# Box attention with size waves computed once and the division of p on GpSimd

## What was changed

The size waves sin and cos of 100 (log w_i - log w_j) are written by the addition theorem: sines and cosines of 100 log w are taken once for all boxes in a new step, `box_features`, and each unit multiplies them on TensorE with 64 rows in place of two products of 128 rows. The unit's VectorE chain keeps the two distances alone. The multiplication of p by 1/rsum goes from VectorE to GpSimd. The copy of ctxT's tile is gone, the loop is written out, the geometry product is made one unit earlier in two halves, and the loads are put in another order.

```diff
-    COMPARE, REDUCE = 9, 6
+    COMPARE, REDUCE = 4, 6
-        logs, turns, angles, feats = (sb(n, [P, 4, P]) for n in ("logs", "turns", "angles", "feats"))
-        spread = sb("spread", [P, 4, H, S])
-        loads_first(k, bj, bi, dict(wq=wq, wk=wk, wv=wv, wo=wo, bq=bq, bk=bk, bg=bg, bv=bv, bo=bo, wg=wg_bc))
-        layer_norm(k)
+        spread = sb("spread", [P, 2, H, S])
+        waves_j, sizes = sb("waves_j", [P, 2, 16, S]), sb("sizes", [P, 2, 8, S])
+        logs, turns, angles, feats = (sb(n, [P, 2, P]) for n in ("logs", "turns", "angles", "feats"))
+        with ExitStack() as first:
...
+            box_loads(k, t)
+            box_features(k, t, psF)
+        layer_norm(k, ahead=lambda sp: weight_loads(k, t, sp))
-        def schedule(engine, step):
-            for i in (-2, -1, 0):
-                step(i)
-            with engine.Fori(1, NT - 2) as i:
-                step(i)
-            for i in (NT - 2, NT - 1, NT):
-                step(i)
+        def schedule(step):
+            for i in range(-3, NT + 1):
+                step(i)
...
             @block.gpsimd
-                        nc.gpsimd.tensor_copy(ctx_u[:], ctxT[:, tile_cols(i)]).then_inc(sig("ctx_ready").sem, 1)
+                for i in range(NT):
+                    pool.wait_ge(*sig("inv_ready").got(i + 1))
+                    nc.gpsimd.tensor_tensor(v3(p, H), v3(p, H), cols(rsum), ALU.mult).then_inc(sig("p_ready").sem, 1)

             @block.tensor
+                def relate(j, part):
+                    if part == 0:
+                        pe.wait_ge(*sig("geo_sines").got(j + 1))
+                        pe.wait_ge(*sig("qT_ready").got(j + 1))
+                    for h in range(part * HP // 2, (part + 1) * HP // 2):
+                        for c in range(2):
+                            last = nc.tensor.matmul(psA[:, h * P:(h + 1) * P], spread[:, c, 2 * h:2 * h + 2, :],
+                                                    feats[:, c, :], start=(c == 0), stop=False, skip_group_check=True)
+                        rows, own = slice(h // 4 * S, h // 4 * S + S), h % 4 * 2
+                        last = nc.tensor.matmul(psA[:, h * P:(h + 1) * P],
+                                                sizes[rows, j // 8, own:own + 2, :],
+                                                waves_j[rows, j // 8, 2 * (j % 8):2 * (j % 8) + 2, :],
+                                                start=False, stop=True, skip_group_check=True)
+                    last.then_inc(sig("g_proj").sem, 1)

                 def step(i):
                     if is_unit(i):
-                        pe.wait_ge(*sig("geo_sines").got(i + 1))
+                        pe.wait_ge(*sig("kT_ready").got(i + 1))
                         pe.wait_ge(*sig("qT_ready").got(i + 1))
-                        for h in range(HP):
-                            for c in range(4):
-                                last = nc.tensor.matmul(psA[:, h * P:(h + 1) * P], spread[:, c, 2 * h:2 * h + 2, :],
-                                                        feats[:, c, :], start=(c == 0), stop=(c == 3))
-                        last.then_inc(sig("g_proj").sem, 1)
                         scores(nc, psD, qT, kT, True).then_inc(sig("s_ready").sem, 1)
...
                         last.then_inc(sig("y_ready").sem, 1)
+                    if is_unit(i + 1):
+                        relate(i + 1, 0)
                     if is_unit(i):
                         pe.wait_ge(*sig("p_ready").got(i + 1))
...
                         last.then_inc(sig("p_turned").sem, 1)
+                    if is_unit(i + 1):
+                        relate(i + 1, 1)

             @block.vector
                 def compare(j):
-                    then(nc.vector.tensor_tensor(near, lo, hi, ALU.add), n + 1)
-                    then(nc.vector.tensor_tensor(size, hi, lo, ALU.subtract), n + 2)
-                    then(nc.vector.tensor_scalar(size, size, 1.0, None, ALU.add), n + 3)
-                    then(nc.vector.reciprocal(size, size), n + 4)
-                    then(nc.vector.tensor_tensor(by_seq(size), by_seq(size), of_query(size_i), ALU.mult), n + 5)
-                    then(nc.vector.tensor_tensor(by_seq(near), of_query(sum_i), by_seq(near), ALU.subtract), n + 6)
+                    then(nc.vector.tensor_tensor(by_seq(near), of_query(sum_i), by_seq(near_j[:, :, j * P:(j + 1) * P]),
+                                                 ALU.subtract), n + 1)
...
                 def step(i):
-                    if is_unit(i + 1):
-                        reduce(i + 1)
-                    if is_unit(i + 2):
-                        compare(i + 2)
...
                         add_bias(kT, psB, bk).then_inc(sig("kT_ready").sem, 1)
+                        dve.wait_ge(*sig("q_proj").got(i + 2))
+                        add_bias(qT, psA, bq).then_inc(sig("qT_ready").sem, 1)
...
                         nc.vector.reciprocal(rsum[:], rsum[:]).then_inc(sig("inv_ready").sem, 1)
-                        dve.wait_ge(*sig("inv_ready").got(i + 1))
-                        nc.vector.tensor_tensor(v3(p, H), v3(p, H), cols(rsum), ALU.mult).then_inc(sig("p_ready").sem, 1)
-                    if is_unit(i + 1):
-                        dve.wait_ge(*sig("q_proj").got(i + 2))
-                        add_bias(qT, psA, bq).then_inc(sig("qT_ready").sem, 1)
...
                         nc.vector.tensor_tensor(rows, psC[:, 0:D], rows, ALU.add).then_inc(sig("x_added").sem, 1)
+                    if is_unit(i + 2):
+                        reduce(i + 2)
+                    if is_unit(i + 3):
+                        compare(i + 3)

             @block.scalar
                 def step(i):
-                    if is_unit(i):
-                        for h in range(HP):
-                            last = nc.scalar.activation(g[:, h * P:(h + 1) * P], psA[:, h * P:(h + 1) * P], ACT.Relu,
-                                                        bias=bg[:, h:h + 1])
-                        last.then_inc(sig("g_ready").sem, 1)
-                    if is_unit(i + 2):
-                        nc.scalar.activation(logs[:], logs[:], ACT.Ln).then_inc(sig("geo_lns").sem, 1)
                     if is_unit(i):
                         nc.scalar.activation(p[:], p[:], ACT.Exp, scale=scale).then_inc(sig("p_exp").sem, 1)
-                    if is_unit(i + 1):
-                        nc.scalar.activation(feats[:], angles[:], ACT.Sin).then_inc(sig("geo_sines").sem, 1)
                     if is_unit(i - 1):
                         copy_heads(nc, oT, psC).then_inc(sig("oT_ready").sem, 1)
+                    if is_unit(i + 1):
+                        relu(i + 1, 0)
                     if is_unit(i):
                         nc.scalar.copy(pT[:], psD[:]).then_inc(sig("pT_ready").sem, 1)
+                    if is_unit(i + 1):
+                        relu(i + 1, 1)
+                    if is_unit(i + 2):
+                        nc.scalar.activation(feats[:], angles[:], ACT.Sin).then_inc(sig("geo_sines").sem, 1)
+                    if is_unit(i + 3):
+                        nc.scalar.activation(logs[:], logs[:], ACT.Ln).then_inc(sig("geo_lns").sem, 1)
```

More of the change, by code:

```diff
@@ L35 @@
 LN_EPS = 1e-5
+TWO_PI = 2 * math.pi
+COARSE = 6.28125
+FINE = TWO_PI - COARSE
+MAGIC = 1.5 * 2.0 ** 23
 DEPTH = 6
@@ L130, in layer_norm, with _ @@
         with nc.Block() as block:
+            @block.sync
+            def _(sp):
+                if ahead:
+                    ahead(sp)
             @block.vector
             def _(dve):
+                dve.wait_ge(k.loaded["x"].sem, k.loaded["x"].count)
                 nc.vector.tensor_reduce(mean[:], x[:], AX.X, ALU.add).then_inc(step.sem, 1)
@@ L185, in layer_norm, with box_loads, _ @@
     k.counted(ln_step=2, ln_centred=1, ln_squared=1, ln_varied=1, ln_scaled=2, ln_normal=NG, ln_turned=NG, ln_out=NG)
+def box_loads(k, t):
+    nc, d, load = k.nc, k.dram, loader(k)
+    with nc.Block() as block:
+        @block.sync
+        def _(sp):
+            load(sp, "boxes", t["rows"][:], d["box_rows"])
+            load(sp, "boxes", t["ends"][:], d["box_ends"])
+            for half in range(2):
+                load(sp, "boxes", t["bi"][half * S:half * S + S], d["boxes_col"])
+            for half in range(2):
+                rows = slice(half * S, half * S + S)
+                load(sp, "boxes", t["wg_near"][rows], d["L0_wg_near"][half].partition_broadcast(S))
+                load(sp, "boxes", t["bg"][rows], d["L0_bg"][half].partition_broadcast(S))
+        @block.scalar
+        def _(act):
+            for n, tile in (("pick", t["pick"]), ("size_phase", t["size_phase"]), ("phase", k.phase), ("eye2", k.eye2),
+                            ("ident", k.ident), ("eps", k.eps)):
+                load(act, "consts", tile[:], d[n])
+            load(act, "consts", t["own_seq"][:], d["own_seq"])
+            load(act, "consts", t["wg_size"][:], d["L0_wg_size"])
+            load(act, "consts", k.down[:], d["down"].partition_broadcast(P))
```

(198 more changed lines are left out.)

122 lines of the change are left out of this document (34 added, 88 removed).

## What the kernel has to compute

```python
delta_x = jnp.log(jnp.clip(jnp.abs((cx - jnp.swapaxes(cx, 1, 2)) / w), 0.001, None))
delta_y = jnp.log(jnp.clip(jnp.abs((cy - jnp.swapaxes(cy, 1, 2)) / h), 0.001, None))
delta_w = jnp.log(w / jnp.swapaxes(w, 1, 2))
delta_h = jnp.log(h / jnp.swapaxes(h, 1, 2))
mul = 100.0 * pos                     # pos: the four deltas
emb = jnp.concatenate([jnp.sin(mul), jnp.cos(mul)], axis=-1)
g = jax.nn.relu(jnp.einsum('bnmd,hd->bhnm', emb, Wg) + bg[None, :, None, None])
a = jnp.einsum('bhqd,bhkd->bhqk', q, k) / jnp.sqrt(jnp.float32(D_K))
...                                   # softmax weighted by max(g, 1e-6), times v, times Wo, added to x
```

## Where the time went without the edit

| | before |
|---|---|
| median of 3 runs | 2867.72 us (2867.57 to 2869.39) |
| the profiled execution's own time | 2868.24 us |
| its span, mean granted TensorE clock | 2866.4 us, 0.94 |
| TensorE, VectorE, ScalarE, GpSimd busy over the span | 87%, 66%, 59%, 36% |
| TensorE, VectorE busy from 100 to 300 us | 92%, 91 to 94%; granted clock 1.00 |
| granted clock at 40 to 60, 60 to 100, 400 to 480 us | 0.84, 0.74, 0.86 |
| VectorE on sizes in a unit: L349, L350, L351, L353 | 0.43, 0.43, 0.29, 0.43 us |
| load of l_bj (4096 KB) | 11.9 us to landing |

### Its profile

One profiled execution on the slowest core, in us unless ns is written; L12 is line 12 of the kernel. 1 busy time (PEld: TensorE's weight loads), 2 busy tenths in 40 slices (PEclk: granted clock), 3 DMA queues, 4 the chain that ended last, 5 costly groups with the idle time before them and its releaser, 6 DMA issues.

```text
span 2866.4 us, 62509 instructions
## 1 busy us (share of the span) xinstructions
PE 2482.8 (87%) x25648; PEld 1701.9 (59%) x25648; DVE 1903.6 (66%) x2616; ACT 1696.1 (59%) x2094; POOL 1046.1 (36%) x625
## 2 busy tenths in 40 slices
PE   1999979995868799656899999999999999999986
PEld 1888857774546555443566666565566566666653
DVE  5899841114468333436788878878888888887872
ACT  1455443342333211226788888888888888888873
POOL 0000000000000000005766766766666666676660
PEclk8999989997888799767999999999999999999998
DMA  5000020000200000000000100100000010000000
GB/s 187 1 0 0 0 62 7 1 0 0 69 1 0 1 1 0 0 0 16 2 2 2 33 9 2 33 9 2 2 33 9 2 33 9 2 2 2 1 5 12
DMA packets 34027, 39.34 MB, mean 14 GB/s; under 512 B 7932, under 2 KB 28944, under 8 KB 32784
## 3 DMA queue, kind: packets, MB, share of 16 engines
q1 hardware_dynamic: 33088, 36.10, 4.0%
q10 hardware_dynamic: 720, 0.10, 0.0%
HBM read 35.15 MB, written 1.05 MB: 13 GB/s over the span
## 4 chain that ended last, share of the span: by engine, by line
POOL 28%; issue 24%; PE 1%; POOLq 0%; ACT 0%; DVE 0%
POOL lt_rotated L1282 14%; POOL lt_scaled L1288 7%; POOL lt_p L1304 6%; POOL lt_xs L1296 1%; PE lt_psC L1205 1%; PE lt_psC L1213 0%; POOLq L1287 0%; PE lt_psC L1177 0%; ACT lt_gl L1352 0%; DVE lt_hT L1458 0%; POOLq L1281 0%; POOLq L1075 0%; PE lt_psC L1222 0%; DVE x_rows L1519 0%; DVE lt_end L1474 0%
## 5 line engine op out<-in xcount | busy, mean ns | idle before, releaser
L1288 POOL TENSOR_TENSOR lt_scaled<-lt_rotated,lt_norms 128x1024 f32<-128x1024 f32 x192 | 371.4, 1955 | 336.8 <-ACT lt_norms L1346 336.8
L1282 POOL TENSOR_TENSOR lt_rotated<-lt_straight,lt_crossed 128x1024 f32<-128x1024 f32 x192 | 451.2, 2370 | 35.3 <-DVE lt_crossed L1442 35.2
L605 POOL COPY na_kv_u<-ctxT_sb 128x512 f32 (+1 forms) x8 | 4.9, 614 | 602.7 <-SPq L596 557.4
L1304 POOL TENSOR_TENSOR lt_p<-lt_p,lt_rsum 128x1024 f32<-128x1024 f32 x96 | 182.6, 1902 | 111.5 <-DVE lt_rsum L1499 111.4
L1448 DVE TENSOR_REDUCE lt_norm_sums<-lt_squares 128x32 f32<-128x2048 f32 x96 | 218.5, 2276 | 0.0
L1747 DVE SCALAR_TENSOR_TENSOR x_rows<-psY,route_weights,x_rows 128x128 f32 (+1 forms) x256 | 72.1, 344 | 214.6 <-PE psY L1703 214.1
L1728 ACT ACTIVATE hT<-psH,w_l_b 128x512 f32<-128x512 f32 x160 | 109.7, 687 | 167.8 <-PE psH L1693 167.0
L1116 PE MATMUL lt_psA<-bank,lt_xs 128*128 128x512 f32 x384 | 193.8, 628 | 4.6 <-POOL lt_xs L1296 3.3
L1485 DVE TENSOR_REDUCE lt_rmax<-lt_psD 128x16 f32<-128x1024 f32 x96 | 117.6, 1225 | 107.2 <-PE lt_psD L467 107.2
L1132 PE MATMUL lt_psD<-bank,lt_xs 128*128 128x512 f32 x384 | 180.6, 593 | 2.4 <-DVE lt_p L1488 2.4
L1116 PE MATMUL lt_psB<-bank,lt_xs 128*128 128x512 f32 x384 | 181.3, 594 | 0.4 <-issue 0.4
(11 more groups left out here) (287 smaller groups left out, 5968.8 us busy)
## 6 DMA issues: line engine op xcount, KB each, us to landing
bank<-in_L_Wqkv SPq DMA_DIRECT2D x6, 1536.0 KB, 8.5
l_bj<-in_boxes_row SPq DMA_DIRECT2D x1, 4096.0 KB, 11.9
bank<-in_L_Wo SPq DMA_DIRECT2D x6, 512.0 KB, 10.2
bank<-in_L_ffn_w SPq DMA_DIRECT2D x1, 2048.0 KB
lt_w<-in_L_W SPq DMA_DIRECT2D x6, 341.0 KB
w_l_W<-in_L_ffn_W SPq DMA_DIRECT2D x3, 512.0 KB, 6.3
ctxT_sb<-in_ctxT SPq DMA_DIRECT2D x1, 1024.0 KB, 8.5
w_l_w<-in_L_ffn_W SPq DMA_DIRECT2D x2, 512.0 KB
```

The source lines that it names most:

```text
L1282: nc.gpsimd.tensor_tensor(rotated[:, which, :], straight[:, which, :], crossed[:, which, :], ALU.add).then_inc(sig("qk_rotated").sem, 1)
L1288: nc.gpsimd.tensor_tensor(v3(scaled[:, which, :], H), v3(rotated[:, which, :], H), cols(norms[:, which * H:(which + 1) * H]), ALU.mult).th ...
L1304: nc.gpsimd.tensor_tensor(v3(p[:], H), v3(p[:], H), cols(rsum[:]), ALU.mult).then_inc(sig("p_ready").sem, 1)
```

## Forecast, written ahead of the run

The prediction took TensorE and VectorE as both about full before, and TensorE alone as setting the pace after. From 2867.7 us it took 46 us for the units and 14 us for the start: 2808 us, range 2786 to 2835.

## Measured

The kernel now needs 0.56% less time.

| | before | after |
|---|---|---|
| median | 2867.94 us (4 runs) | 2852.07 us (4 runs, 2851.03 to 2853.20) |
| ratio | 1 | 0.9944 (95% interval 0.9927 to 0.9961) |
| the profiled execution: time, span | 2868.24, 2866.4 us | 2852.22, 2850.4 us |
| first row maximum | 79.5 us | 72.7 us |
| one unit, (last - first maximum) / 15 | 19.57 us | 18.95 us |

A forecast was written before the change was run, and what follows sets the result against it.

The forecast's parts named there:

- a quarter of the geometry is saved: TensorE in each unit: one of four geometry products per head pair goes, 1.8 us of 7.3 us a unit.
- VectorE falls from the limit: VectorE in each unit: loses 5.8 us and falls to about 13 us, so that TensorE alone sets the pace.
- The idle time of TensorE goes: TensorE before the output and V projections: most of its 1.5 us of idle time a unit should go.
- GpSimd's multiplication is hidden: Normalisation of p on GpSimd: about 1.9 us a unit, hidden behind TensorE's projections and next geometry, about 1.5 us to spare.
- The first unit comes 14 us earlier: Start up before the first unit: the first row maximum, at 79.5 us before, should come some 14 us earlier.
- The dampers: Likeliest reasons for a smaller gain: the granted clock falling in a denser stage, or the unrolled code arriving late.
- the side of the result: Whole kernel: faster 0.95, same 0.02, slower 0.03; slower through instruction fetch and GpSimd stalls of 4.5 us a unit, about 2880 us.
- 46 us were expected from the units: The units: about 16.5 us each in place of 19.57 us, which saves 15 x 3.1 = 46 us.

## Looking back

### Why the forecast missed

**The main cause.** The change took the kernel from 2867.94 to 2852.07 us, where 2808 us (2786 to 2835) were forecast. The three products of a head pair alternate between 128 and 64 rows, and TensorE loses 0.16 to 0.18 us at every change of height. A head pair took 1.06 us where six records at the old 0.114 us make 0.69 us. With the 64-row product widened to 128 rows by zeros, and nothing else changed, the kernel took 2805.20 us in place of 2852.07 us. So 47 us of gain were lost on 64-row products that look smaller, about 42 in the units and 6 ahead of the first. With the 64-row products kept, but placed behind the 128-row products of their half (another geometry, by the same instructions), the kernel took 2814.45 us, so it is the alternation that costs and not the 64-row product.

**The step that failed: a quarter of the geometry is saved.** The forecast took 1.8 us off TensorE's unit, because one of four products goes. It priced the new product like the others and passed over its height of 64 rows, which the diff shows in the slice `rows`. The geometry of a unit grew from 7.3 to about 8.3 us (twice the 4.13 us of a half, from 213.25 to 217.38 us). With all products at 128 rows a unit took 16.18 us, close to the forecast 16.5 us; with the change it took 18.95 us. With four 128-row products put back it took 17.91 us and the kernel 2832.53 us: the reduction from four products to three cost time in this form. The Trainium skill (TensorEngine Tiling (Array Packing), Key Properties) says that changing the tiling mode, not just the tile, drains TensorE. The traces agree in the direction, with the 0.12 us pauses of the weight loads at each change beside it; what the array does in them no trace shows.

**VectorE falls from the limit.** Right: from 200 to 300 us it was busy 93.6 us and is busy 66.1. Over five units in the middle of the stage (185.54 to 281.02 us) it is busy 65.96 us, 13.2 us a unit in place of 18.3, where about 13 us were forecast. It lost 5.1 us and not the 5.8 us of the forecast, as one operation beside GpSimd's multiplication grew by 0.6 us (below).

**The idle time of TensorE goes.** Right: 1.5 us a unit before the V and output projections fell to 0.1 us. With the four products put back, the rest of the change was worth 1.66 us a unit.

**GpSimd's multiplication is hidden.** Right: it took 1.90 us as forecast and ended 2.2 us before the transposes start, where 1.5 us to spare were forecast; with all products at 128 rows 0.75 us remain. With the multiplication back on VectorE the kernel took 2851.71 us, no different. One side effect was not forecast: the VectorE operation that runs beside it took 0.94 us in place of 0.34 us. It costs nothing here, as VectorE waits for TensorE anyway.

**The first unit comes 14 us earlier.** It came 6.8 us earlier, at 72.7 us in place of 79.5. The start of the first geometry, before and then after:

```profile
67.94 10.35 PE L275 MATMUL l_psA<-l_feats,l_spread 128*128 128x128 f32 x64 [19.61 <-ACT l_feats L441]
```

```profile
55.65 1.19 PE L426 MATMUL l_psA<-l_feats,l_spread 128*128 128x128 f32 x4 [5.66 <-DVE l_qT L519]
...
57.49 1.22 PE L426 MATMUL l_psA<-l_feats,l_spread 128*128 128x128 f32 x4
...
59.37 1.22 PE L426 MATMUL l_psA<-l_feats,l_spread 128*128 128x128 f32 x4
...
70.61 1.98 PE L627 MATMUL l_psD<-l_kT,l_qT 64*64 64x64 f32 x64
```

It starts 12.3 us earlier, though the layer norm starts later (27.89 us in place of 25.75): what shrank is the way from the first K projection to the geometry, 11.1 us (from 44.55 us) in place of 25.5 us (from 42.43 us), with the spread and the work on sizes out of it. But the geometry lasts until the scores at 70.61 us, 15.0 us in place of 10.3, and the scores behind it take 1.9 us in place of 1.1. A head pair took 1.87 us, from 57.49 to 59.37, and the clock stayed at half for the whole first geometry. With 128-row products alone the early head pairs took 1.28 us and the later ones, at full clock, 0.67 us, and the first maximum came at 66.5 us, 13 us earlier. So the failed step cost time here as well, in the changes of height and in a clock that rose late.

**The dampers and the side of the result.** The forecast named a lower clock in a denser stage and late code. The steady stage kept a clock of 1.00, and TensorE showed no idle time in it, so neither happened there. The direction was right, but the gain was 0.6% where 2% were forecast. The 2808 us are 0.1% from the 2805.20 us of the kernel without changes of height; the measured 2852.07 us lies beyond the upper bound of 2835 us, because the mixed heights were on no list of risks. By the numbers: 46 us were expected from the units and 9.3 came, 14 from the start and 6.8 came.

### What to carry to other kernels

Count changes of product height in TensorE's stream as a cost of their own, here 0.16 to 0.18 us each at full clock, the price of about one and a half 128-column records (0.114 us). A product of 64 rows among products of 128 saved nothing in this kernel. Padding its operand with zeros to 128 rows took 47 us off. Collecting such products behind each other took 38 us off, but the order tried here computed another geometry, so it stays a bound on the time and not a finished remedy. A busy TensorE isn't evidence of work: compare its records per 100 us (1265 with mixed heights, 1466 with the padded product, busy 99 us both times), and look at the gaps between weight loads.

### What the runs showed of the hardware

The granted clock did not rise while the heights alternated. In the first geometry of the kernel after, TensorE shows as busy without a break from 55.7 us, yet the clock stayed at 0.50 (the lower level, 1.2 GHz) for 16 us. It rose between 72 and 76 us, when products of one height had come: the scores from 70.61 us, still at 0.50, then the k projection. The windows of the kernel after:

```profile
56.00:60.00 4.00, 4.00 (x15) 3.10 (x15) 3.35 (x10) 0.00 (x0) 0.00 (x0) 0.50 1.06 292
60.00:64.00 4.00, 4.00 (x15) 3.10 (x14) 0.00 (x0) 0.78 (x4) 0.00 (x0) 0.50 0.17 46
64.00:68.00 4.00, 4.00 (x14) 2.89 (x13) 0.00 (x0) 0.36 (x2) 0.00 (x0) 0.50 0.00 0
68.00:72.00 4.00, 4.00 (x61) 3.32 (x64) 0.00 (x0) 1.27 (x5) 0.00 (x0) 0.50 0.01 2
72.00:76.00 4.00, 4.00 (x43) 3.88 (x36) 2.53 (x3) 3.94 (x5) 0.00 (x0) 0.59 0.00 0
76.00:80.00 4.00, 4.00 (x25) 2.92 (x24) 3.44 (x3) 1.67 (x2) 0.00 (x0) 1.00 0.00 0
```

And those of the kernel with 128-row products alone, whose geometry starts at 57.1 us:

```profile
56.00:60.00 4.00, 2.90 (x13) 2.94 (x14) 3.69 (x10) 0.00 (x0) 0.00 (x0) 0.50 1.05 290
60.00:64.00 4.00, 4.00 (x26) 4.00 (x26) 1.08 (x3) 1.14 (x4) 0.00 (x0) 0.68 0.50 136
64.00:68.00 4.00, 4.00 (x91) 3.81 (x90) 1.44 (x2) 2.64 (x6) 0.00 (x0) 1.00 0.01 2
```

There the clock had risen to 1.00 (2.4 GHz) by 64 us. The same window of the kernel with p multiplied on VectorE, of the one with the 64-row products collected and of the one with four 128-row products:

```profile
64.00:68.00 4.00, 4.00 (x14) 2.91 (x13) 0.00 (x0) 0.39 (x2) 0.00 (x0) 0.50 0.00 0
```

```profile
64.00:68.00 4.00, 4.00 (x78) 3.93 (x67) 3.17 (x3) 3.94 (x7) 0.00 (x0) 1.00 0.00 2
```

```profile
64.00:68.00 4.00, 4.00 (x91) 3.81 (x90) 0.87 (x1) 2.04 (x5) 0.00 (x0) 1.00 0.01 2
```

The first, whose heights alternate too, stayed at 0.50 until 72 us. So the split follows the alternation in all five traces, one for each kernel. The kernel with the products collected fell back once, to 0.57 from 76 to 80 us, behind 2.04 us in which TensorE waited. Once up, the clock stayed at 1.00 in the steady units of the change though the heights went on alternating. The cause of this was not tested by itself.

With the clock at 0.50 a head pair with its two changes took 1.87 us and one without a change 1.28 us, about 0.3 us for a change.

A VectorE operation that ran beside GpSimd's multiplication of p took 0.94 us in every steady unit, and 0.34 us with GpSimd idle. The traces show the two together and not what holds the operation up.
